# Residual of four groups by TensorE from diagonal products in a binary ResNet block on eight cores

## The chip, the cores and the metric

One Trainium2 chip, all eight of its cores. Each core computes 32 of the 256 output channels for all 32 images. No data passes between cores. The metric is the device time of the slowest core in microseconds. The TensorE clock is shown in the profile as the granted share of full speed.

## The reference

The input is x, 32 images of 256 channels of 28x28. Two layers follow each other:

```python
a1 = binary_activation(x, alpha_a1, beta_a1)          # a sign, in effect
out = batchnorm(conv3x3(a1, binarize_weight(w1)), g1, b1)
out = maxout(out + x, pos1, neg1)                     # pos*relu(v) - neg*relu(-v)
x1 = out
a2 = binary_activation(out, alpha_a2, beta_a2)
out = batchnorm(conv3x3(a2, binarize_weight(w2)), g2, b2)
out = maxout(out + x1, pos2, neg2)
```

Batch norm takes mean and variance over images and pixels. The residual of the second layer is x1 = pos1*relu(v) - neg1*relu(-v), which equals neg1*v + (pos1 - neg1)*relu(v), with v = normalized first convolution plus x.

## The kernel before, in words

Every core computes the first convolution for all 256 channels (the second layer needs all of them) and the second one for its own 32. Four images make a group (`QUAD`), and there are eight groups; a group's 4 x 32 own channels fill the 128 partitions.

**First stage, to about 255 us.** Convolution one, image by image, into `conv` as int16, with its statistics.

**Second stage, 265 to 398 us.** A loop over m (image m, with 12 more steps behind the 32 images; L1204 ff. on VectorE) holds the order of each engine by hand. For image m and both channel halves o, TensorE adds the border terms by a small matmul (`spread`, L510) and for o = 1 the input by an fp32 matmul (`finish_input`, L573); VectorE normalizes out of PSUM into `late` (`normalize`, L1068). GpSimd adds the input of half 0 (`add_input`, L1366). ScalarE takes two signs of each half (`signs2`, L780 and L782), VectorE takes the larger of them (`larger_sign`, L1081), for image m - 3. Images reach ScalarE in order, and `signs2(m)` waits for `larger_sign(m - 2)`. In every fourth image VectorE adds the input in PSUM itself (`add_upper`, L1076).

SP stores the own 32 channels of v, partitions 0 to 31 of `late`, into `x1(g)`, the buffer in which the four images of group g stand one below the other (L410). Step and group of an image are `g, step = (m - START) // QUAD, (m - START) % QUAD` with START = 6. At step 0 VectorE makes the residual of the group: `own_branch(g)` (L1087), relu(v) times `own_bend` = pos1 - neg1 into a spare buffer, and `own_maxout(g)` (L1091), v times neg1 plus that, in place. Then it copies channel sums (L1102), copies the convolution of the group before out of PSUM (`copy_z2`, L1096, step 2) and takes its statistics (`statistics2`, L1119, step 3).

TensorE computes the second convolution of a group in units spread over the steps (`products2`, L602), its channel sums (L496) and its border terms (`spread2`, L616 and L618). The banks `z2_bank` turn over: the next group's may be written once VectorE has copied them.

**The last sums, 398 to 414 us.** The second convolution of the last two groups, TensorE nearly alone.

**Final pass.** When all statistics are in, TensorE adds them over the four partition blocks (L681) and VectorE works out `scale2`, `bias2` and `linbias2` in a chain of small operations (L1129 to L1138). The output of a group is bend2 * relu(n + bias2) + (neg2 * n + linbias2), with n = scale2 * z2 + x1. The groups 0 to 4 (`ON_VECTOR`) have n from VectorE (L1238); 5, 6 and 7 (`ON_PE`) from TensorE, by two fp32 products for each half: `diagonal` (the identity times scale2) with z2, and the identity with x1 (L688, L689), 12 calls in all. ScalarE makes the relu (L867) and the line (L869); the line of groups 1, 3, 4 is made by GpSimd (L1396). VectorE joins them (L1244), two groups behind (`AHEAD`), and SP stores (L413). All engines take the groups from 0 to 7:

```python
for g in ON_PE:
    pe.wait_ge(z2_copied, QUADS if g == QUADS - 1 else g + 1)
    pe.wait_ge(x1_ready, g + 1)
    for r in range(2):
        to, part = final_banks(g)[:, r, 0:TILE], slice(TILE * r, TILE * r + TILE)
        nc.tensor.matmul(to, diagonal, z2(g)[:, part], start=True, stop=False)
        last = nc.tensor.matmul(to, ident32, x1(g)[:, part], start=False, stop=True)
    last.then_inc(on_pe_done, 1)
```

The buffer `w1t` holds the second sign of `signs2` until the last `larger_sign`, and `diagonal` afterwards.

Of the kernel before, what the change touches and what calls it, by code (L numbers as in the profile page):

```python
# [16 lines left out]
IMAGES, CHANNELS, SIDE = 32, 256, 28  # L17
# [6 lines left out]
TILE = ROWS * SIDE  # L24
# [23 lines left out]

SIGN2_AT = (1, 2, 3)

ON_PE = [5, 6, 7]

ON_VECTOR = [g for g in range(QUADS) if g not in ON_PE]

LINE_BY_POOL = [1, 3, 4]

AHEAD = 2

# [23 lines left out]
def binary_resnet_block(nc, x, w1, w2, params, ident16, rows16, const32, out):  # L82
# [5 lines left out]
    with ctx:  # L88
# [148 lines left out]

        diagonal = w1t[:, 0:256].bitcast(fp32)

        def final_banks(g):  # L240

            return prod[:, {5: 2, 6: 0, 7: 1}[g], :, :]

        def box_row(j):

# [79 lines left out]
        final_ready = sem("final_ready")  # L325
        normal_ready = sem("normal_ready")
        relu_ready = sem("relu_ready")
        out_ready = sem("out_ready")
        out_stored = sem("out_stored")

# [26 lines left out]
        @block.sync  # L357
        def _(sp):
            part = FAN // W1_PARTS

            def load_x(n):
                sp.dma_start(xs[:, n % X_SLOTS, :, :].rearrange("p o f -> p (o f)"), x[n]).then_inc(
                    x_loaded[n % X_SLOTS], 16)

            def load_half(m, o):

                sp.dma_start(xs[:, m % X_SLOTS, o, :], x[m, :, o * PIX:(o + 1) * PIX]).then_inc(
                    half_loaded[o][m % X_SLOTS], 16)

            for o in range(HALVES):  # L370
                for c in range(W1_PARTS):
                    sp.dma_start(wraw[:, o, c * part:(c + 1) * part],
                                 w1[o * 128:(o + 1) * 128, c * part:(c + 1) * part]).then_inc(w1_loaded[o][c], 16)
            for k in range(X_SLOTS):
                load_x(k)
            sp.dma_start(w2raw, w2).then_inc(w2_loaded, 16)
            sp.dma_start(masks[:, :, :].rearrange("p a b -> p (a b)"), rows16[:, 128:128 + TILE].bitcast(fp16)).then_inc(masks_loaded, 16)
            sp.dma_start(place[:, :, 0, :], rows16[:, 128 + TILE:].bitcast(bf16).rearrange(
                "p (j m) -> p j m", j=QUAD)).then_inc(ones_loaded, 16)
            for k in range(X_SLOTS, IMAGES):  # L380

                sp.wait_ge(q_ready, k - X_SLOTS + 1)
                load_x(k)
            sp.wait_ge(q_ready, IMAGES)
            for m in range(X_SLOTS):
                for o in (1, 0):
                    load_half(m, o)

            sp.wait_ge(stat_term, IMAGES)
            sp.wait_ge(box_edged, QUADS)  # L390
            for at, lo, hi in mask_rows:
                end = at + hi - lo
                one = rows16[at:end, 128:128 + TILE].bitcast(fp16).rearrange("p (g f) -> p g f", g=1)
                sp.dma_start(box[at:end, :, :], one.to_broadcast([hi - lo, QUADS, TILE])).then_inc(mask_rows_loaded, 16)
            for m in range(IMAGES):
                g, j = m // QUAD, m % QUAD

                for o in (1, 0):
                    if o == 0:
                        sp.wait_ge(x_added, m + 1)  # L400
                    elif upper_by_vector(m):
                        sp.wait_ge(upper_added, m // QUAD + 1)
                    else:
                        sp.wait_ge(fin_term, 2 * m + 2)
                    if m + X_SLOTS < IMAGES:
                        load_half(m + X_SLOTS, o)


                sp.wait_ge(fin_used, 2 * (QUAD * g + 1) + 2)
                sp.dma_start(x1(g)[OWN * j:OWN * j + OWN, :], late[0:OWN, m % V_SLOTS, 0, :]).then_inc(own_moved[j], 16)  # L410
            for g in range(QUADS):
                sp.wait_ge(out_ready, g + 1)
                sp.dma_start(out[g], x1(g)).then_inc(out_stored, 16)  # L413
            sp.wait_ge(out_stored, 16 * QUADS)

        @block.tensor
        def _(pe):
# [259 lines left out]
                if step == 3 and 0 <= g < QUADS:  # L677
                    products2(g, range(12, 16))

            pe.wait_ge(both_ready, 1)  # L680
            nc.tensor.matmul(prod[:, 0, 0, 0:2], comb, both2, start=True, stop=True).then_inc(total_ready, 1)  # L681
            pe.wait_ge(diagonal_ready, 1)
            for g in ON_PE:
                pe.wait_ge(z2_copied, QUADS if g == QUADS - 1 else g + 1)
                pe.wait_ge(x1_ready, g + 1)
                for r in range(2):
                    to, part = final_banks(g)[:, r, 0:TILE], slice(TILE * r, TILE * r + TILE)
                    nc.tensor.matmul(to, diagonal, z2(g)[:, part], start=True, stop=False)  # L688
                    last = nc.tensor.matmul(to, ident32, x1(g)[:, part], start=False, stop=True)  # L689
                last.then_inc(on_pe_done, 1)  # L690

        @block.scalar
        def _(act):
# [155 lines left out]

            for m in range(IMAGES):  # L850
                signs2(m)
            act.wait_ge(z2_stat, QUADS)
            for r in range(2):
                last = nc.scalar.activation(z2(QUADS - 1)[:, TILE * r:TILE * r + TILE], z2_bank(QUADS - 1, r)[:, 0:TILE],
# [1 line left out]
            last.then_inc(z2_copied, 1)  # L856
            take_root(3, root[:, 0:1], t[0][:, 0:1])
            act.wait_ge(final_ready, 1)
            for g in range(QUADS):
                if g in ON_VECTOR:  # L860
                    act.wait_ge(normal_ready, ON_VECTOR.index(g) + 1)
                    bend_in, bend_to, line_to = z2(g), spare(g, 1), spare(g, 0)
                else:
                    act.wait_ge(on_pe_done, ON_PE.index(g) + 1)
                    bend_in = final_banks(g)[:, :, 0:TILE]
                    bend_to, line_to = (spare(g, k).rearrange("p (r c) -> p r c", r=2) for k in (1, 0))
                last = nc.scalar.activation(bend_to, bend_in, ACT.Relu, bias=bias2)  # L867
                if g not in LINE_BY_POOL:
                    last = nc.scalar.activation(line_to, bend_in, ACT.Identity, bias=linbias2, scale=lin2)  # L869
                last.then_inc(relu_ready, 1)  # L870

        @block.vector
        def _(dve):
# [210 lines left out]
            def own_branch(g):  # L1084
                for j in range(QUAD):
                    dve.wait_ge(own_moved[j], 16 * (g + 1))
                ts(spare(g, 0), x1(g), 0.0, own_bend, ALU.max, ALU.mult).then_inc(straight_ready, 1)  # L1087

            def own_maxout(g):
                dve.wait_ge(straight_ready, g + 1)  # L1090
                stt(x1(g), x1(g), own_neg, spare(g, 0), ALU.mult, ALU.add).then_inc(x1_ready, 1)  # L1091

            def copy_z2(g):
# [29 lines left out]
            def norm_coefficients2():  # L1123
                dve.wait_ge(z2_stat, QUADS)
                link(nc.vector.bn_aggr(mv2, zst[:, :, :, :].rearrange("p g r s -> p (g r s)")))  # L1125
                copy(both2[:, 0:1], mv2[:, 0:1])
                stt(both2[:, 1:2], mv2[:, 0:1], mv2[:, 0:1], mv2[:, 1:2], ALU.mult, ALU.add).then_inc(both_ready, 1)
                dve.wait_ge(total_ready, 1)
                link(copy(tot2, prod[:, 0, 0, 0:2]))  # L1129
                m2, e2 = tot2[:, 0:1], tot2[:, 1:2]  # L1130
                b, c = t[1][:, 0:1], t[2][:, 0:1]
                link(stt(b, m2, m2, e2, ALU.mult, ALU.subtract))
                link(ts(b, b, kk2_square, 0.0, ALU.mult, ALU.max))
                inverse_root(3, 1)
                link(tt(scale2, c, kk2_gain, ALU.mult))
                link(stt(nbias2, scale2, m2, prm[:, B2:B2 + 1], ALU.mult, ALU.subtract))
                ts(bias2, nbias2, -1.0, None, ALU.mult)
                ts(linbias2, nbias2, lin2, -1.0, ALU.mult, ALU.mult).then_inc(final_ready, 1)  # L1138
# [66 lines left out]
            for m in range(IMAGES + 3 * QUAD):  # L1205
# [2 lines left out]
                    larger_sign(m - 3)  # L1208
                if m < IMAGES:
                    normalize(m, 0)  # L1210
                if step == 0 and 0 <= g < QUADS:
                    own_branch(g)
                if step == 1 and 0 <= g < QUADS:
                    copy_channel_sums2(g)
# [8 lines left out]
                if m < IMAGES:  # L1223
                    if upper_by_vector(m):
                        dve.wait_ge(upper_added, m // QUAD + 1)
                    normalize(m, 1)
                if step == 0 and 0 <= g < QUADS:
                    own_maxout(g)
                if step == 3 and 0 <= g - 1 < QUADS and m >= IMAGES:
                    statistics2(g - 1)  # L1230
            norm_coefficients2()
            ts(diagonal, ident32, scale2, None, ALU.mult).then_inc(diagonal_ready, 1)
            for k in range(QUADS + AHEAD):
                if k < len(ON_VECTOR):
                    g = ON_VECTOR[k]
                    dve.wait_ge(z2_copied, g + 1)
                    dve.wait_ge(x1_ready, g + 1)
                    stt(z2(g), z2(g), scale2, x1(g), ALU.mult, ALU.add).then_inc(normal_ready, 1)  # L1238
                if k >= AHEAD:
                    g = k - AHEAD  # L1240
                    dve.wait_ge(relu_ready, g + 1)
                    if g in LINE_BY_POOL:
                        dve.wait_ge(line_ready, LINE_BY_POOL.index(g) + 1)
                    stt(x1(g), spare(g, 1), bend2, spare(g, 0), ALU.mult, ALU.add).then_inc(out_ready, 1)  # L1244
# [232 lines left out]
```

## Time and profile before

| | |
|---|---|
| median of 3 runs | 437.97 us (437.56 to 438.49) |
| the profiled execution | 438.6 us, its span 436.8 us on core 3 |
| spans of the eight cores | 433.6 to 436.8 us |
| VectorE busy | 394.5 us, 90% of the span |
| TensorE busy | 366.1 us, 84% |
| ScalarE busy | 349.4 us, 80% |
| GpSimd busy | 157.9 us, 36% |
| mean granted TensorE clock | 0.946 to 0.956 |

Times in the rows are microseconds from the start of core 3's span. The profiled time exceeds the span by 1.8 us, what lies around the first and the last instruction. Engines are written PE (TensorE), DVE (VectorE), ACT (ScalarE), POOL (GpSimd), SP (SyncE). A number in a row behind the start is a duration; operations of one engine overlap by about 0.1 us, so costs are also read from start to start.

### The profile page before, as it was taken

How to read it: one execution, taken by the hardware profiler on the slowest of the kernel's cores; microseconds unless marked ns; L12 is line 12 of the kernel's file. 1: busy time of each engine (PE TensorE's matmuls, PEld its weight loads, DVE VectorE, ACT ScalarE, POOL GpSimd, SP SyncE). 2: the span in 40 equal slices, each digit the busy share in tenths (PEclk: the TensorE clock that was granted, in tenths of full speed). 3: DMA queues.
4: the chain of work that ended last, by engine and by line, in shares of the span. 5: the costliest groups of instructions: out<-in, count | busy, mean ns of one | idle time of the engine just before them, and what ended most of it. 6: DMA issues, size and time to landing. Idle time of an engine off the chain costs nothing. (4 is left out here: it accounts for less than half of the span.)

```text
span 436.8 us, 8402 instructions; the slowest of 8 cores (433.6 to 436.8 us)
## 1 busy us (share of the span) xinstructions
PE 366.1 (84%) x3233; PEld 188.2 (43%) x3233; DVE 394.5 (90%) x620; ACT 349.4 (80%) x463; POOL 157.9 (36%) x184
## 2 busy tenths in 40 slices
PE   0189899899999999999999624879989989898963
PEld 0045445455555554545545312234444444444431
DVE  4579989999999999999999987599999999999686
ACT  1898988789899998989977435889889899899055
POOL 7005730440400304006052404437566475565022
PEclk9999989999999999999999965589999999999968
DMA  7978232424334233232070023767867768650006
GB/s 207 341 199 289 83 140 75 147 75 148 94 129 149 95 127 136 91 144 75 2 221 2 1 31 83 248 186 223 251 186 231 216 173 257 210 164 21 2 37 257
DMA packets 19293, 62.75 MB, mean 144 GB/s; under 512 B 3206, under 2 KB 4022, under 8 KB 19126
## 3 DMA queue, kind: packets, MB, share of 16 engines
q1 hardware_dynamic: 18678, 61.92, 44.6%
q8 instruction: 25, 0.41, 0.4%
q10 hardware_dynamic: 576, 0.30, 0.3%
q14 instruction: 14, 0.11, 0.1%
HBM read 55.79 MB, written 3.21 MB: 135 GB/s over the span
## 5 line engine op out<-in xcount | busy, mean ns | idle before, releaser
L558 PE MATMUL prod<-q,w1t 128*128 128x392 f16 (+3 forms) x1152 | 199.2, 330 | 0.7 <-ACT w1t L802 0.7
L558 PEld LDWEIGHTS prod<-q,w1t 128*128 128x128 f16 x1152 | 109.7, 98 | 83.5 <-issue 12.4
L1366 POOL TENSOR_TENSOR late<-late,xs 128x784 f32<-128x784 f32 x32 | 61.3, 1914 | 72.7 <-DVE late L1068 72.7
L780 ACT ACTIVATE q<-late,small 128x784 f16<-128x784 f32 x64 | 66.4, 1037 | 15.5 <-DVE q L1081 7.2
L1068 DVE SCALAR_TENSOR_TENSOR late<-conv,small,prod 128x784 f32<-128x784 int16 x64 | 64.9, 1020 | 8.2 <-PE prod L510 8.1
L743 ACT ACTIVATE late<-late 128x784 f32<-128x784 f32 x64 | 54.7, 855 | 18.2 <-DVE late L987 17.6
L987 DVE SCALAR_TENSOR_TENSOR late<-term,small,conv 128x784 f32<-128x784 f32 x60 | 61.7, 1028 | 6.4 <-PE term L510 6.4
L782 ACT ACTIVATE w1t<-late,small 128x784 f16<-128x784 f32 x64 | 65.9, 1029 | 0.0
L980 DVE TENSOR_TENSOR conv<-conv,late 128x1568 int16<-128x1568 int16 x64 | 65.0, 1015 | 0.1
L972 DVE SCALAR_TENSOR_TENSOR late<-late,prod 128x784 int16<-128x784 int16 x64 | 61.7, 964 | 2.9 <-ACT late L738 2.7
L738 ACT ACTIVATE late<-prod 128x784 int16<-128x784 f32 x64 | 52.5, 820 | 10.8 <-PE prod L558 10.6
L1281 POOL TENSOR_TENSOR vert<-sums 128x420 f16<-128x420 f16 x8 | 7.2, 906 | 144.4 <-ACT sums L762 144.4
L702 ACT ACTIVATE q<-xs,small 128x1568 f16<-128x1568 f32 x32 | 54.0, 1689 | 0.0
L573 PE MATMUL prod<-xs,c 128*128 128x392 f32 x96 | 44.2, 589 | 9.7 <-DVE late L1068 9.0
L602 PE MATMUL prod<-q,w2t 128*32 128x378 f16 (+3 forms) x792 | 37.7, 327 | 1.5 <-DVE conv L1096 1.5
L1081 DVE TENSOR_TENSOR q<-q,w1t 128x1568 f16<-128x1568 f16 x32 | 37.0, 1155 | 0.5 <-ACT w1t L782 0.5
L972 DVE SCALAR_TENSOR_TENSOR conv<-conv,prod 128x784 int16<-128x784 int16 x32 | 30.9, 966 | 0.3 <-ACT conv L738 0.3
L738 ACT ACTIVATE conv<-prod 128x784 int16<-128x784 f32 x32 | 26.1, 815 | 5.8 <-PE prod L558 5.3
L573 PEld LDWEIGHTS prod<-xs,c 128*128 128x128 f32 x96 | 18.7, 217 | 27.5 <-DVE late L1068 16.6
L510 PE MATMUL prod<-box,place 64*128 64x392 f16 x132 | 23.7, 369 | 7.8 <-DVE late L1068 4.0
L602 PEld LDWEIGHTS prod<-q,w2t 128*32 128x32 f16 x792 | 19.1, 96 | 14.7 <-issue 3.3
L510 PEld LDWEIGHTS prod<-box,place 64*128 64x128 bf16 x132 | 6.1, 95 | 35.4 <-issue 19.4
(222 smaller groups left out, 384.0 us busy)
## 6 DMA issues: line engine op xcount, KB each, us to landing
xs<-x SPq DMA_DIRECT2D x32, 784.0 KB, 4.4
xs<-x SPq DMA_DIRECT2D x64, 392.0 KB, 4.8
conv<-late SPq DMA_DIRECT2D x32, 98.0 KB, 4.3
out<-conv SPq DMA_DIRECT2D x8, 392.0 KB, 2.8
conv<-w SPq DMA_DIRECT2D x6, 384.0 KB, 9.0
conv<-w SPq DMA_DIRECT2D x1, 1152.0 KB, 18.6
c<-const ACTq DMA_DIRECT2D x1, 192.0 KB, 10.9
box<-rows SPq DMA_DIRECT2D x2, 85.8 KB
```

The lines of the kernel that those rows point to most:

```text
L558: last = nc.tensor.matmul(prod[:, i, r, 0:TILE].rearrange(rc, c=SIDE)[:, part[0], part[1]], w1c[:, GROUP_CHUNKS * i + c, :], window(n, h, ...
L573: nc.tensor.matmul(prod[:, 1, r, 0:TILE], ident32, xs[:, m % X_SLOTS, 1, TILE * r:TILE * r + TILE], start=True, stop=False)
L602: last = nc.tensor.matmul(z2_bank(g, r)[OWN * j:OWN * j + OWN, 0:TILE].rearrange(rc, c=SIDE)[:, part[0], part[1]], w2t[:, h, tap, :], wind ...
L738: nc.scalar.activation(to.rearrange("p (r c) -> p r c", r=2), prod[:, i, :, 0:TILE], ACT.Copy, scale=1.0 / PACK).then_inc(upper_ready, 1)
L743: nc.scalar.activation(z[:, o, :], z[:, o, :], ACT.Square, accum_out=zsq[:, o, n:n + 1]).then_inc(squared, 1)
L780: nc.scalar.activation(inner(m)[:, o, :, :], late[:, slot, o, :].rearrange(rc, c=SIDE), ACT.Sign, bias=bias_sign[:, o:o + 1], scale=scale_ ...
L782: last = nc.scalar.activation(other_sign[:, m % 2, o * PIX:(o + 1) * PIX], late[:, slot, o, :], ACT.Sign, bias=bias_sign[:, o:o + 1], scal ...
L972: stt(to.rearrange("p (r c) -> p r c", r=2), up.rearrange("p (r c) -> p r c", r=2), -PACK, prod[:, i, :, 0:TILE], ALU.mult, ALU.add).then_ ...
L980: tt(whole, whole, hl[:, n % 2, i - 1, :, :].rearrange("p o f -> p (o f)"), ALU.add).then_inc(ready, 1)
L987: stt(z[:, o, :].rearrange("p (r c) -> p r c", r=2), stat_bank(n)[:, :, 0:TILE], boxval[:, o:o + 1], conv[:, n, o, :].rearrange("p (r c) - ...
L1068: stt(late[:, slot, o, :].rearrange("p (r c) -> p r c", r=2), conv[:, m, o, :].rearrange("p (r c) -> p r c", r=2), scale[:, o:o + 1], prod ...
L1366: tt(late[:, slot, 0, :], late[:, slot, 0, :], xs[:, m % X_SLOTS, 0, :], ALU.add).then_inc(x_added, 1)
```

## The change

The residual of groups 3 to 6 is no longer made by VectorE in the second stage. After the last signs ScalarE writes relu(v) of these groups into their spare buffers. VectorE makes two more diagonal matrices, the identity times neg1 and times pos1 - neg1, once the sign buffer is free. At the end TensorE sums three products for each half of these groups: neg1 with v, pos1 - neg1 with relu(v), scale2 with z2, 24 calls instead of 12. The first two don't need the statistics and stand partly ahead of and around the totals' matmul, which moves to another bank. Groups 0, 1, 2 and 7 stay with VectorE, GpSimd makes the lines of 1, 2 and 7, and ScalarE, VectorE and SP take the groups in the order 0, 1, 3, 2, 4, 7, 5, 6.

```diff
-ON_PE = [5, 6, 7]
-ON_VECTOR = [g for g in range(QUADS) if g not in ON_PE]
-LINE_BY_POOL = [1, 3, 4]
+ON_PE = [3, 4, 5, 6]
+ON_VECTOR = [0, 1, 2, 7]
+FINAL_ORDER = [0, 1, 3, 2, 4, 7, 5, 6]
+LINE_BY_POOL = [1, 2, 7]
...
+        neg_diagonal, bend_diagonal = w1t[:, 256:512].bitcast(fp32), w1t[:, 512:768].bitcast(fp32)
         def final_banks(g):
-            return prod[:, {5: 2, 6: 0, 7: 1}[g], :, :]
+            return {3: prod[:, 0, :, :], 4: prod[:, 2, :, :], 5: term, 6: prod[:, 1, :, :]}[g]
...
-            for g in range(QUADS):
-                sp.wait_ge(out_ready, g + 1)
+            for g in FINAL_ORDER:
+                sp.wait_ge(out_ready, FINAL_ORDER.index(g) + 1)
                 sp.dma_start(out[g], x1(g)).then_inc(out_stored, 16)
...
-            pe.wait_ge(both_ready, 1)
-            nc.tensor.matmul(prod[:, 0, 0, 0:2], comb, both2, start=True, stop=True).then_inc(total_ready, 1)
-            pe.wait_ge(diagonal_ready, 1)
+            def residual(g, slopes, of, start=False):
+                for r in range(2):
+                    nc.tensor.matmul(final_banks(g)[:, r, 0:TILE], slopes, of[:, TILE * r:TILE * r + TILE],
+                                     start=start, stop=False)
+            pe.wait_ge(slopes_made, 1)
+            pe.wait_ge(own_bent, len(ON_PE))
             for g in ON_PE:
-                ...
+                if g == ON_PE[-1]:
+                    pe.wait_ge(total_used, 1)
+                    pe.wait_ge(diagonal_ready, 1)
+                residual(g, neg_diagonal, x1(g), start=True)
+                if g == ON_PE[0]:
+                    pe.wait_ge(both_ready, 1)
+                    nc.tensor.matmul(prod[:, 1, 1, 0:2], comb, both2, start=True, stop=True).then_inc(total_ready, 1)
+                residual(g, bend_diagonal, spare(g, 1))
+                if g == ON_PE[1]:
+                    pe.wait_ge(z2_copied, QUADS)
+                if g == ON_PE[2]:
+                    pe.wait_ge(diagonal_ready, 1)
+                for done in (ON_PE[0:3] if g == ON_PE[2] else ON_PE[3:] if g == ON_PE[3] else []):
+                    for r in range(2):
+                        last = nc.tensor.matmul(final_banks(done)[:, r, 0:TILE], diagonal,
+                                                z2(done)[:, TILE * r:TILE * r + TILE], start=False, stop=True)
+                    last.then_inc(on_pe_done, 1)
...
             for m in range(IMAGES):
                 signs2(m)
+            for g in ON_PE:
+                for j in range(QUAD):
+                    act.wait_ge(own_moved[j], 16 * (g + 1))
+                nc.scalar.activation(spare(g, 1), x1(g), ACT.Relu).then_inc(own_bent, 1)
             act.wait_ge(z2_stat, QUADS)
...
-            for g in range(QUADS):
+            for g in FINAL_ORDER:
                 if g in ON_VECTOR:
                     act.wait_ge(normal_ready, ON_VECTOR.index(g) + 1)
...
+            def make_slopes():
+                dve.wait_ge(q2_ready, IMAGES)
+                ts(neg_diagonal, ident32, own_neg, None, ALU.mult)
+                ts(bend_diagonal, ident32, own_bend, None, ALU.mult).then_inc(slopes_made, 1)
...
-                if step == 0 and 0 <= g < QUADS:
+                if step == 0 and g in ON_VECTOR:
                     own_branch(g)
...
-                if step == 0 and 0 <= g < QUADS:
+                if step == 0 and g in ON_VECTOR:
                     own_maxout(g)
+                if m == IMAGES + 2:
+                    make_slopes()
...
                 if k >= AHEAD:
-                    g = k - AHEAD
-                    dve.wait_ge(relu_ready, g + 1)
+                    g = FINAL_ORDER[k - AHEAD]
+                    dve.wait_ge(relu_ready, k - AHEAD + 1)
```

## Rows read from the trace of the kernel before

**Rows 1.** Windows: busy us (xinstructions) of PE, PEld, DVE, ACT, POOL; PEclk, DMA share, GB/s

```profile
352.00:370.00 18.00, 16.79 (x245) 7.75 (x241) 18.00 (x22) 16.15 (x18) 10.90 (x7) 1.00 0.72 215
...
406.00:415.00 9.00, 8.06 (x168) 4.18 (x160) 5.66 (x11) 0.29 (x1) 0.00 (x0) 1.00 0.01 2
415.00:437.00 22.00, 10.97 (x26) 5.95 (x26) 16.54 (x30) 12.28 (x16) 6.02 (x3) 0.78 0.37 146
```

**Rows 2.** Waits of TensorE, 340 to 415 us: us in total, times, longest

```profile
PE prod L573 <- DVE late L1068: 3.3, 3, 1.1
PE prod L602 <- DVE conv L1096: 1.5, 1, 1.5
```

**Rows 3.** Timeline of VectorE, second stage: start, us, operation

```profile
358.24 0.62 DVE L1087 TENSOR_SCALAR conv<-conv,small 128x784 f32<-128x784 f32 x1
358.77 1.02 DVE L1068 SCALAR_TENSOR_TENSOR late<-conv,small,prod 128x784 f32<-128x784 int16 x1
359.71 1.69 DVE L1091 SCALAR_TENSOR_TENSOR conv<-conv,prm 128x784 f32<-128x784 f32 x1
361.33 0.96 DVE L1081 TENSOR_TENSOR q<-q,w1t 128x1568 f16<-128x1568 f16 x1
...
364.60 1.47 DVE L1081 TENSOR_TENSOR q<-q,w1t 128x1568 f16<-128x1568 f16 x1
...
375.39 0.62 DVE L1087 TENSOR_SCALAR conv<-conv,small 128x784 f32<-128x784 f32 x1
...
405.94 1.04 DVE L1091 SCALAR_TENSOR_TENSOR conv<-conv,prm 128x784 f32<-128x784 f32 x1
```

**Rows 4.** Timeline of GpSimd, the same stretch

```profile
358.48 2.09 POOL L1366 TENSOR_TENSOR late<-late,xs 128x784 f32<-128x784 f32 x1 [1.94 <-DVE late L1068]
363.38 1.86 POOL L1366 TENSOR_TENSOR late<-late,xs 128x784 f32<-128x784 f32 x1 [2.80 <-DVE late L1068]
```

**Rows 5.** Timeline of ScalarE: its first operation after the last signs

```profile
414.71 0.50 ACT L854 ACTIVATE conv<-term 128x392 f32<-128x392 f32 x1 [10.35 <-DVE zst L1119]
```

**Rows 6.** The chain that ended last, second convolution and totals: start, us, what

```profile
401.42 3.12 PE prod L602 x67
...
413.90 0.18 PE prod L618
...
415.66 0.40 PE prod L681 x2
```

**Rows 7.** Windows of 1 us, columns as in rows 1

```profile
417.00:418.00 1.00, 0.00 (x0) 0.00 (x0) 0.62 (x4) 0.17 (x1) 0.00 (x0) 0.56 0.00 0
...
424.00:425.00 1.00, 1.00 (x4) 0.58 (x4) 1.00 (x2) 1.00 (x2) 0.45 (x1) 1.00 0.65 257
```

**Rows 8.** Timeline of TensorE, final pass (a call is two instructions)

```profile
419.03 1.68 PE L688 MATMUL prod<-conv,w1t 128*128 128x392 f32 x2 [2.98 <-DVE w1t L1232]
...
425.50 0.82 PE L688 MATMUL prod<-conv,w1t 128*128 128x392 f32 x2
426.16 0.82 PE L689 MATMUL prod<-conv,c 128*128 128x392 f32 x2
```

**Rows 9.** Timeline of ScalarE, final pass

```profile
420.01 0.95 ACT L867 ACTIVATE conv<-conv,small 128x784 f32<-128x784 f32 x1 [2.84 <-DVE conv L1238]
420.87 1.03 ACT L869 ACTIVATE conv<-conv,small,prm 128x784 f32<-128x784 f32 x1
421.80 1.78 ACT L867 ACTIVATE conv<-conv,small 128x784 f32<-128x784 f32 x2
...
427.23 0.90 ACT L867 ACTIVATE conv<-prod,small 128x784 f32<-128x784 f32 x1
...
428.92 0.91 ACT L867 ACTIVATE conv<-prod,small 128x784 f32<-128x784 f32 x1
```

**Rows 10.** Timeline of VectorE, the last five outputs

```profile
428.09 5.47 DVE L1244 SCALAR_TENSOR_TENSOR conv<-conv,small 128x784 f32<-128x784 f32 x5 [0.81 <-POOL conv L1396]
```

**Rows 11.** The output stores (L413): from issue to landing

```profile
DMA to landing us min/median/max: 2.4/2.8/3.1
```

More of the change, by code:

```diff
@@ L327, in binary_resnet_block @@
         relu_ready = sem("relu_ready")
+        slopes_made = sem("slopes_made")
+        own_bent = sem("own_bent")
+        total_used = sem("total_used")
         out_ready = sem("out_ready")
@@ L678, in _ @@
                     products2(g, range(12, 16))
-            pe.wait_ge(both_ready, 1)
-            nc.tensor.matmul(prod[:, 0, 0, 0:2], comb, both2, start=True, stop=True).then_inc(total_ready, 1)
-            pe.wait_ge(diagonal_ready, 1)
-            for g in ON_PE:
[L684 to L690, printed above, removed]
+            def residual(g, slopes, of, start=False):
[4 more added lines that the diff above has]
+            pe.wait_ge(own_bent, len(ON_PE))
+            for g in ON_PE:
+                if g == ON_PE[-1]:
[15 more added lines that the diff above has]
+                    last.then_inc(on_pe_done, 1)
         @block.scalar
@@ L1087, in own_branch @@
                 ts(spare(g, 0), x1(g), 0.0, own_bend, ALU.max, ALU.mult).then_inc(straight_ready, 1)
+            def make_slopes():
+                dve.wait_ge(q2_ready, IMAGES)
+                ts(neg_diagonal, ident32, own_neg, None, ALU.mult)
+                ts(bend_diagonal, ident32, own_bend, None, ALU.mult).then_inc(slopes_made, 1)
             def own_maxout(g):
-                dve.wait_ge(straight_ready, g + 1)
+                dve.wait_ge(straight_ready, ON_VECTOR.index(g) + 1)
                 stt(x1(g), x1(g), own_neg, spare(g, 0), ALU.mult, ALU.add).then_inc(x1_ready, 1)
@@ L1128, in norm_coefficients2 @@
                 dve.wait_ge(total_ready, 1)
-                link(copy(tot2, prod[:, 0, 0, 0:2]))
+                copy(tot2, prod[:, 1, 1, 0:2]).then_inc(total_used, 1)
+                dve.wait_ge(total_used, 1)
                 m2, e2 = tot2[:, 0:1], tot2[:, 1:2]
@@ L1236, in _ @@
                     dve.wait_ge(z2_copied, g + 1)
-                    dve.wait_ge(x1_ready, g + 1)
+                    dve.wait_ge(x1_ready, k + 1)
                     stt(z2(g), z2(g), scale2, x1(g), ALU.mult, ALU.add).then_inc(normal_ready, 1)
                 if k >= AHEAD:
-                    g = k - AHEAD
-                    dve.wait_ge(relu_ready, g + 1)
+                    g = FINAL_ORDER[k - AHEAD]
+                    dve.wait_ge(relu_ready, k - AHEAD + 1)
                     if g in LINE_BY_POOL:
```

## The prediction

> **What bounds the kernel now.** I read the windows first. In the second convolution's stage, which runs to 398 us, VectorE is busy for all of an 18 us window, TensorE for 16.8, ScalarE for 16.2, GpSimd for 10.9 [rows 1]: VectorE is the bound, with TensorE close behind. From 406 to 415 us TensorE is busy 8.06 of 9 us and ScalarE only 0.29; in the last 22 us VectorE (16.5) and ScalarE (12.3) lead [rows 1]. Then TensorE's waits: from 340 to 415 us it waits three times for a normalization of VectorE (L1068), 1.1 us each, and once for the copy of z2 (L1096), 1.5 us; together 4.8 us, its only stalls worth a row [rows 2]. So three limits follow each other: VectorE to 398 us, TensorE until the last sum at 414.1 us, where the chain runs through its matmuls from 401.4 us [rows 6], and then the final pass.
>
> One group of four images takes 375.39 - 358.24 = 17.15 us on VectorE [rows 3]. TensorE has 17.15 - 1.1 = 16.05 us of work in it [rows 2, 3]. ScalarE, with 16 sign passes to a group, is idle for 18 - 16.15 = 1.85 us of the window [rows 1].
>
> **Removed from VectorE.** For groups 3 to 6, at images 18, 22, 26 and 30, `own_branch` (L1087) and `own_maxout` (L1091) go. From start to start they take 358.77 - 358.24 = 0.53 and 361.33 - 359.71 = 1.62 us, 2.15 together [rows 3]. Not all of it is work. `own_maxout` lasts 1.69 us here and 1.04 at 405.94 us, where GpSimd has nothing left to do [rows 3]. It ends at 361.40, and GpSimd's addition that it collides with at 360.57; the `larger_sign` that ends at 366.07 follows an addition that ended at 365.24 [rows 3, 4]. Both end 0.83 us after GpSimd does. So VectorE waited for GpSimd to finish, and the operation that now comes next, `larger_sign`, will do that waiting. The Trainium skill, SBUF — State Buffer, in its list on reading the diagram of the ports, says that VectorE with two inputs in SBUF and GpSimd hold the shared pair exclusively, one instruction at a time; by that rule, the trace agrees, the change saves VectorE some 1.5 us a group, where without it 2.15 would be saved.
>
> The sum by the rows: 0.53 + 0.94 = 1.47 us is surely free (0.94 is what L1068 and L1091 cost unhindered, 359.71 - 358.77 [rows 3]); 0.68 moves to `larger_sign` where it still meets the addition. I followed one group through with these starts. Without `own_branch` the normalization behind it is bound by its spread matmul and starts only 0.4 us earlier. `larger_sign` then ends about 1.0 us earlier, held by GpSimd. At the end of the group the normalization for which TensorE waits comes about 1.0 us earlier, and the 1.1 us stall is nearly closed. TensorE then runs back to back, so a group can't gain more than 1.1 plus scraps of 0.1. VectorE gains another 0.9 to 1.0 in each group after the first. I take 1.0 for each of the three stalls, 3.0, and another 1.0 from group 6: it comes before the 1.5 us wait for the copy of z2, which falls to about 0.5. **Second stage: -4.0 us.** Its bounds are -2.0, if half of each saving goes in collisions with GpSimd, and -5.1, if all of 4.8 and 0.3 in gaps vanishes.
>
> What is late next? ScalarE's idle time of some 1.8 us a group [rows 1] falls to 0.8, and nothing else. From 401.4 us on the chain is TensorE's own work [rows 6] and moves forward as a block. GpSimd's 10.9 us [rows 1] don't come near. SP's 32 stores of own slices into x1 stay as they are; VectorE's wait for them goes in these four groups and comes back on ScalarE, behind the last signs.
>
> **Added to ScalarE.** Four Relu passes of 128x784 behind the last signs, 0.86 us from start to start [rows 9], 3.5 us. Its queue is empty there: its next operation, the copy of the last z2, comes after 10.35 us of idleness [rows 5]. A table load, should Relu after Sign need one, would be hidden there too. Cost 0; without that gap it would be 3.5.
>
> **Added to VectorE.** `make_slopes`, two scalings of a 128x128 tile, ahead of the copy of the last channel sums. Each is below the 0.62 us of the same operation on 128x784 [rows 3], so both below 1.2; I estimate 0.5. From 406 to 415 us VectorE is idle for 9 - 5.66 = 3.3 us, waiting for TensorE [rows 1], and that hides them. Cost 0, at most 1.2 if that cover were gone.
>
> **The final pass** I count in the clock of before, then shift it by the -4.0. TensorE's last sum ends at 414.08, its tiny matmul of the totals comes at 415.66 [rows 6]. That one now has two calls of residual(3) ahead of it from 414.08. An fp32 call of 128x392 takes 426.16 - 425.50 = 0.66 us at full clock [rows 8], so they are over at 415.5: 0, at most +0.1. After it, from 416.0 us, come 2 calls for group 3, 4 for group 4 and 4 for group 5, then 2 for group 3's z2: 12 x 0.66 = 7.9, so group 3 is ready at about 424.0 us. `diagonal` was ready by 419.03 [rows 8].
>
> ScalarE begins the pass at 420.01 [rows 9]. In the new order it makes 0 (two passes, 0.86 and 0.93 from start to start), 1 (one), and stands before group 3 at 420.01 + 0.86 + 0.93 + 0.85 = 422.65 [rows 9]. **A new wait of 1.35 us.** Behind it stand group 2, which was ready, and everything else. Then 3 (1.69 for a pair on PSUM, 428.92 - 427.23 [rows 9]), 2 (0.86), 4 (1.69), 7 (0.86), 5 (1.69), 6 (1.69 and 0.15 of tail) end at 432.65. TensorE's last six calls end at 430.5, and group 6 is wanted at 430.8: just in time. VectorE's last output follows, 1.0 us, to 433.7, where it ended at 433.56 [rows 10]: +0.15. VectorE has 12 passes instead of 13 and GpSimd three as before, so it waits more than once and is not the bound.
>
> One gain is left. Before, the last five outputs left VectorE at one a pass (5.47 us for five [rows 10]), and a store was in flight when the next came: landing took 2.4 us at least and 3.1 at most [rows 11]. Now the last store comes 1.7 us after the one before and should be near 2.5: -0.6. I take the whole final pass at -0.4, between +0.5 (no gain in the store, more waiting) and -0.7.
>
> **Sum:** -4.0 - 0.4 = -4.4 us. The profiled execution took 438.6 us with a span of 436.8; the median of the runs is 437.97, 0.6 below. I expect a span of 432.4 and a profiled time of 434.2, and a median of 437.97 - 4.4 = 433.6 us.
>
> **Rivals.** *Collisions eat it.* VectorE is freed but meets GpSimd's addition more often, as GpSimd starts right behind each first normalization. Each group gives 0.5 instead of 1.0: -2.0 - 0.4, 435.6 us. For it: 0.83 us after every addition is lost whenever VectorE comes early. Against it: the addition's place moves forward with VectorE.
>
> *TensorE's clock, the slower side.* Between 417 and 418 us, three after TensorE's last sum, the granted clock fell from full to half (mean 0.56), and it was back at 1.00 at 424, five after TensorE resumed at 419 [rows 6, 7, 8]. TensorE now bears the pass: if it were at the lower of its levels (1.2 GHz) from 416.0 on, its 22 calls of 1.31 us would end at 444.8, and the end would be some 14 us later, 447.6 us with the rest of the sum (14 - 0.6 - 4.0 = +9.6). It decides above some 8 us at the lower level, as each of them loses 0.5; with the five us of before it loses 2.4, and the result is 436.0. Against it: no gap longer than 0.3 us is left ahead of these calls, where before there were 1.6 and 3.0 [rows 6, 8]. The clock outlasted the first of those.
>
> *The change does nothing there.* If another engine kept the stage at 17.15 us, only the final pass would be left, 437.6 to 438.1. ScalarE's 1.85 us of idleness and TensorE's stalls speak against it; both name VectorE.
>
> *TensorE back to back everywhere:* -5.1 - 0.6, 432.3 us, the good end of my own case.
>
> **Chances.** Forecast with its good end 0.62; collisions 0.22; clock 0.09, of which 0.04 at 436 and 0.05 above 438.9; nothing 0.07. A measurement of this kernel can tell about 0.2%, 0.9 us, from no change. Faster by more: 0.62 + 0.22 + 0.04 = 0.88. Within: 0.06. Slower: 0.06, with a little of the last case. The range goes from 432.0 (below the good end by the scatter of the runs) to 436.3, past the collisions and the short loss of clock.
>
> **What would show it.** Right: L1087 and L1091 four times each; groups 4 to 6 start 16.1 us apart; TensorE's waits for L1068 after 340 us below 1 us in sum, and that for L1096 about 0.5; `larger_sign` longer than 1.4 us where `own_maxout` stood; the totals' matmul at 411.7; granted clock 1.00 from there on; ScalarE waiting about 1.3 us for TensorE in the third place of the final pass. Wrong: groups still 17 us apart (collisions), PEclk 0.5 in the last slices, or TensorE stalled elsewhere in the group as ScalarE becomes late with its signs.

## The result and the profile after

The changed kernel takes 433.1 us (median of 4 runs, 432.54 to 434.0), the one before 438.04 beside it. The ratio is 0.9893, interval 0.9874 to 0.9912: 4.7 us faster, 3.9 to 5.5. Timed again beside the last experiment it was 433.57 us, ratio 0.9881 (0.9864 to 0.9897). Forecast was 433.6.

The changed kernel's span was 431.3 us on core 4; the eight spans went from 427.9 to 431.3. Lines have moved: L1068 is now L1094, L1081 is L1107, L573 is L580, L602 is L609, L1096 is L1127, L1366 is L1400, L1244 is L1278, L867 is L893.

Two cores of two runs don't reach the second stage at the same time, so each part of the end is measured from a mark of its own: the first from the start of `own_branch` of group 2 (the last place where both kernels are alike) to the start of the last statistics (L1119, now L1150), the second from there to the end of the last output on VectorE, the third from there to the end of the span. These are differences of starts and ends in the timelines, each the median of eight cores; in these two runs the first two spread by some 0.1 us over the cores.

| us | before | after | difference | predicted |
|---|---|---|---|---|
| group 2's mark to the last statistics | 90.20 | 85.81 | -4.4 | -4.0 |
| last statistics to the last output | 19.46 | 19.64 | +0.18 | +0.15 |
| last output to the end of the span | 3.24 | 2.85 | -0.4 | -0.6 |
| sum | | | -4.6 | -4.4 |

The changed profiled run also reached the mark 0.25 us earlier (321.95 against 322.20 in the median; single cores lie up to 3.2 us apart), where the two kernels run the same code; that is no part of the change.

The windows of the changed kernel, one inside the second stage, one over the last sums, one over the rest, with the columns of [rows 1]:

```profile
350.00:368.00 18.00, 17.82 (x274) 8.43 (x266) 17.91 (x21) 17.20 (x19) 11.38 (x8) 1.00 0.76 227
400.60:409.60 9.00, 9.00 (x171) 4.80 (x163) 6.03 (x13) 1.62 (x3) 0.00 (x0) 1.00 0.01 2
409.60:431.30 21.70, 15.49 (x48) 8.50 (x46) 16.26 (x29) 12.05 (x16) 6.61 (x3) 0.98 0.38 149
```

TensorE, ScalarE and GpSimd do more in 18 us than in [rows 1]: 17.8 instead of 16.8, 17.2 instead of 16.2, 11.4 instead of 10.9. VectorE is still full, with less to do: part of its busy time is waiting inside an operation. TensorE's waits, 340 to 430 us:

```profile
PE prod L580 <- DVE late L1094: 0.5, 3, 0.2
PE prod L609 <- DVE conv L1127: 0.4, 1, 0.4
```

They were 3.3 in three and 1.5 in one [rows 2]. What VectorE waits for is in its timeline, here with the two operations that stand where `own_branch` and `own_maxout` stood [rows 3], in two groups one behind the other:

```profile
355.11 2.14 DVE L1094 SCALAR_TENSOR_TENSOR late<-conv,small,prod 128x784 f32<-128x784 int16 x2
357.17 1.83 DVE L1107 TENSOR_TENSOR q<-q,w1t 128x1568 f16<-128x1568 f16 x1
...
371.17 2.13 DVE L1094 SCALAR_TENSOR_TENSOR late<-conv,small,prod 128x784 f32<-128x784 int16 x2
373.22 1.85 DVE L1107 TENSOR_TENSOR q<-q,w1t 128x1568 f16<-128x1568 f16 x1
```

and GpSimd's addition beside the first pair:

```profile
356.30 1.87 POOL L1400 TENSOR_TENSOR late<-late,xs 128x784 f32<-128x784 f32 x1 [1.94 <-DVE late L1094]
```

`larger_sign` takes 1.83 us where it took 0.96, and ends at 359.00, 0.83 us after GpSimd's 358.17, the same 0.83 as in [rows 3, 4]. The groups are 373.22 - 357.17 = 16.05 us apart. GpSimd's addition itself takes 1.87 instead of 2.09 [rows 4].

The chain that ended last, from the second convolution on (start, us, what):

```profile
395.95 3.12 PE prod L609 x59
...
408.44 0.18 PE prod L625
...
410.21 0.38 PE prod L702 x2
410.59 4.06 PE prod L690 x12
414.65 2.63 PE term L690 x8
417.28 1.33 PE prod L710 x4
418.64 0.92 ACT conv L893
...
427.26 1.03 DVE conv L1278
```

From the first of these rows to the end of the last sum it takes 408.62 - 395.95 = 12.67 us, and took 414.08 - 401.42 = 12.66 before [rows 6]: the block moved as a whole. Behind the totals (410.21) TensorE's products are now in the chain, until ScalarE gets group 3. The clock is whole there (windows of the changed kernel):

```profile
411.00:412.00 1.00, 1.00 (x5) 0.58 (x4) 0.64 (x5) 0.20 (x1) 0.00 (x0) 1.00 0.00 0
417.00:418.00 1.00, 1.00 (x4) 0.57 (x3) 1.00 (x2) 0.28 (x1) 1.00 (x2) 1.00 0.00 0
```

And ScalarE's new wait, 1.36 us, is in its timeline:

```profile
418.64 0.92 ACT L893 ACTIVATE conv<-prod,small 128x784 f32<-128x784 f32 x1 [1.36 <-PE prod L710]
```

### The profile page after: what moved, and what is told of

Read it like the earlier page. It is cut to its first block and busy times, and to the rows that moved or that the text cites. A ratio compares the mean times of both kernels' runs of the same rounds, so it can differ in the third digit from the quotient of the medians.

```text
span 431.3 us, 8445 instructions; the slowest of 8 cores (427.9 to 431.3 us)
## 1 busy us (share of the span) xinstructions
PE 369.6 (86%) x3257; PEld 191.1 (44%) x3257; DVE 391.8 (91%) x613; ACT 351.6 (82%) x467; POOL 158.1 (37%) x184
## 5 line engine op out<-in xcount | busy, mean ns | idle before, releaser
L1400 POOL TENSOR_TENSOR late<-late,xs 128x784 f32<-128x784 f32 x32 | 60.5, 1890 | 68.5 <-DVE late L1094 68.5
L802 ACT ACTIVATE q<-late,small 128x784 f16<-128x784 f32 x64 | 66.2, 1035 | 10.9 <-DVE q L1107 6.9
L1094 DVE SCALAR_TENSOR_TENSOR late<-conv,small,prod 128x784 f32<-128x784 int16 x64 | 64.9, 1020 | 6.2 <-PE prod L517 5.7
L580 PE MATMUL prod<-xs,c 128*128 128x392 f32 x96 | 41.9, 563 | 6.6 <-DVE late L1094 6.4
L1107 DVE TENSOR_TENSOR q<-q,w1t 128x1568 f16<-128x1568 f16 x32 | 42.1, 1317 | 0.5 <-ACT w1t L804 0.5
L609 PE MATMUL prod<-q,w2t 128*32 128x378 f16 (+3 forms) x792 | 37.7, 327 | 0.4 <-DVE conv L1127 0.4
L580 PEld LDWEIGHTS prod<-xs,c 128*128 128x128 f32 x96 | 17.8, 206 | 22.8 <-DVE late L1094 11.0
L609 PEld LDWEIGHTS prod<-q,w2t 128*32 128x32 f16 x792 | 19.1, 96 | 13.5 <-issue 3.9
## 6 DMA issues: line engine op xcount, KB each, us to landing
box<-rows SPq DMA_DIRECT2D x2, 85.8 KB
```

The costliest lines, as they stand in the source:

```text
L580: nc.tensor.matmul(prod[:, 1, r, 0:TILE], ident32, xs[:, m % X_SLOTS, 1, TILE * r:TILE * r + TILE], start=True, stop=False)
L609: last = nc.tensor.matmul(z2_bank(g, r)[OWN * j:OWN * j + OWN, 0:TILE].rearrange(rc, c=SIDE)[:, part[0], part[1]], w2t[:, h, tap, :], wind ...
L802: nc.scalar.activation(inner(m)[:, o, :, :], late[:, slot, o, :].rearrange(rc, c=SIDE), ACT.Sign, bias=bias_sign[:, o:o + 1], scale=scale_ ...
L1094: stt(late[:, slot, o, :].rearrange("p (r c) -> p r c", r=2), conv[:, m, o, :].rearrange("p (r c) -> p r c", r=2), scale[:, o:o + 1], prod ...
L1107: tt(inner(m), inner(m), other_sign[:, m % 2, :].rearrange("p (o r c) -> p o r c", o=HALVES, c=SIDE), ALU.max).then_inc(q2_ready, 1)
L1400: tt(late[:, slot, 0, :], late[:, slot, 0, :], xs[:, m % X_SLOTS, 0, :], ALU.add).then_inc(x_added, 1)
```

## The experiments

"Spacing" is the time between the copies of channel sums (L1102 in before) of groups 3 to 6, read on core 3; "stretch", "final pass" and "store" are the three parts of the table above. The runs come from several chips, on which the kernel before took 437.96 to 439.18 us, so medians are compared through the ratio to the one beside them. late_residual and the two small_add runs have two executions each.

| run | median us | ratio to before (interval) | spacing | stretch | final pass | store |
|---|---|---|---|---|---|---|
| before | 438.04 | | 17.16 | 90.20 | 19.46 | 3.24 |
| after | 433.1 | 0.9893 (0.9874 to 0.9912) | 16.06 | 85.81 | 19.64 | 2.85 |
| keep_both | 437.51 | 0.9989 (0.9979 to 0.9999) | 17.17 | 90.23 | 19.64 | 2.82 |
| keep_branch | profile alone | | 16.31 | 86.76 | 19.65 | 2.79 |
| keep_maxout | 436.68 | 0.9977 (0.9965 to 0.9988) | 16.94 | 89.32 | 19.65 | 2.96 |
| stage_only | 433.22 | 0.9886 (0.9866 to 0.9907) | 16.07 | 85.81 | 19.47 | 3.45 |
| late_residual | 440.64 | 1.0062 (1.0042 to 1.0082) | 16.06 | 85.82 | 26.76 | 2.81 |
| small_add_before | 429.1 | 0.9798 (0.9774 to 0.9823) | 16.00 | 84.82 | 19.47 | 3.27 |
| small_add_after | 430.05 | 0.982 (0.9801 to 0.984) | 16.00 | 84.30 | 19.65 | 2.91 |
| order | 432.68 | 0.9884 (0.9868 to 0.9901) | 16.07 | 85.82 | 19.45 | 2.93 |
| tail | 432.28 | 0.9867 (0.985 to 0.9883) | 16.07 | 85.81 | 19.20 | 2.85 |
| tail_more | 431.24 | 0.9839 (0.9824 to 0.9853) | 16.07 | | 19.18 | 2.91 |
| tail_order | 430.86 | 0.982 (0.9803 to 0.9838) | 16.07 | | 18.15 | 3.46 |

(The last two have no operation at the mark of the stretch. Of keep_branch only the profile is used.)

**The two halves of the change.** keep_both puts the operations back on VectorE, unread:

```diff
+                if step == 0 and g in ON_PE:
+                    ts(spare(g, 0), x1(g), 0.0, own_bend, ALU.max, ALU.mult).then_inc(unread_made, 1)
...
+                if step == 0 and g in ON_PE:
+                    stt(spare(g, 0), x1(g), own_neg, spare(g, 0), ALU.mult, ALU.add).then_inc(unread_made, 1)
```

> The changed kernel, but in the second stage VectorE still makes the two residual operations of groups 3 to 6, into a buffer that nobody reads. The final pass is the changed one. Theory (the gain of the second stage is VectorE's removed work): groups are 17.15 us apart again instead of 16.06, from group 2's first residual operation to the last statistics 90.2 us instead of 85.8, the final pass 19.65 as in the changed kernel; in all about 4.4 us slower than the changed kernel, 437.6, within 0.2% of the kernel before. Rival (the gain comes from something else that moved with the change, such as the waits for the own slices): it stays at 85.8 and near 433.

The stretch is back at 90.23, the median at 437.51. stage_only takes the opposite half, the kernel before with the operations left out:

```diff
-                if step == 0 and 0 <= g < QUADS:
+                if step == 0 and g in [0, 1, 2, 7]:
                     own_branch(g)
...
-                if step == 0 and 0 <= g < QUADS:
+                if step == 0 and g in [0, 1, 2, 7]:
                     own_maxout(g)
```

> The kernel before, with its own final pass; the residual's branch for groups 3 to 6 is left out altogether (their x1 stays the raw sum v), groups 0, 1, 2 and 7 as before. Theory: stretch 85.8 as in the changed kernel, final pass 19.46 as before, some 433.3 us. Rival (the new final pass carries part of the gain): clearly above 434.

(In it the residual of the four groups is missing from the output.) It came to 85.81 and 433.22 us. The removed VectorE work is the whole of the -4.4, and the new final pass carries none of it.

**Which of the two operations.** keep_branch and keep_maxout are keep_both with one of the two operations each; the second then reads v twice, since the branch that it would read is not made.

> The changed kernel with only the first of the two operations (0.53 us, scalar with one tensor input) kept on VectorE in groups 3 to 6, its result unread. Theory of the held port: it falls where VectorE would wait for GpSimd's addition anyway, so groups stay 16.06 to 16.15 us apart and the stretch at 85.8 to 86.2. Rival (VectorE is simply full in the changed kernel): each group costs 0.4 to 0.5 more, 16.5 us, stretch 87.5 to 88.

> The changed kernel with only the second operation (two tensor inputs, 0.94 us unhindered) kept on VectorE in groups 3 to 6, its result unread. Theory of the held port: it waits for GpSimd's addition in larger_sign's place, which then adds its own 0.9 behind it, so the groups are 17.1 us apart and nearly all of the gain is gone, stretch 89.9 to 90.2. Rival (work adds up: 17.15 less the 0.53 of the other operation, TensorE's 16.05 being below): 16.6 us, stretch about 88.

Neither theory had the first: 16.31, a cost of 0.25 us a group, half of what the operation takes. Its timelines, VectorE and then GpSimd, say why:

```profile
357.11 0.62 DVE L1250 TENSOR_SCALAR conv<-conv,small 128x784 f32<-128x784 f32 x1
...
358.59 1.71 DVE L1109 TENSOR_TENSOR q<-q,w1t 128x1568 f16<-128x1568 f16 x1
```

```profile
357.36 2.10 POOL L1406 TENSOR_TENSOR late<-late,xs 128x784 f32<-128x784 f32 x1 [1.95 <-DVE late L1096]
```

The addition takes 2.10 instead of 1.87, and `larger_sign` again ends 0.84 after it (360.30 and 359.46). The scaling doesn't cost its own time, which the next wait would swallow; it costs the 0.23 us by which it holds GpSimd up. keep_maxout, 16.94, costs 0.88: nearer to the 17.1 of the held port than to 16.6, but its stretch of 89.32 lies outside both ranges (89.9 to 90.2, and 88). VectorE and then GpSimd:

```profile
358.02 1.82 DVE L1266 SCALAR_TENSOR_TENSOR conv<-conv,prm 128x784 f32<-128x784 f32 x1
359.77 0.96 DVE L1109 TENSOR_TENSOR q<-q,w1t 128x1568 f16<-128x1568 f16 x1
```

```profile
357.14 1.87 POOL L1406 TENSOR_TENSOR late<-late,xs 128x784 f32<-128x784 f32 x1 [1.94 <-DVE late L1096]
```

Now the residual operation ends 0.83 after the addition (359.84, 359.01) and `larger_sign` is back at 0.96. The wait goes to whichever comes first behind the addition; the operation's price is its unhindered 0.9. Together 0.25 + 0.88 = 1.13, where 1.10 was gained, though from start to start the two took 2.15 us.

The same prices stand on VectorE itself, between the normalizations ahead of these operations and behind them. On core 3, before and then after:

```profile
357.29 1.02 DVE L1068 SCALAR_TENSOR_TENSOR late<-conv,small,prod 128x784 f32<-128x784 int16 x1
362.22 1.02 DVE L1068 SCALAR_TENSOR_TENSOR late<-conv,small,prod 128x784 f32<-128x784 int16 x1
```

```profile
354.65 2.14 DVE L1094 SCALAR_TENSOR_TENSOR late<-conv,small,prod 128x784 f32<-128x784 int16 x2
358.45 1.02 DVE L1094 SCALAR_TENSOR_TENSOR late<-conv,small,prod 128x784 f32<-128x784 int16 x1
```

That is 4.93 us and 3.80 us, 1.13 less; keep_branch has 4.05 there (355.14 to 359.19), keep_maxout 4.70 (355.95 to 360.65).

**Without the collisions.** small_add_before and small_add_after leave out 27 of the 28 pixel rows of GpSimd's addition:

```diff
-                tt(late[:, slot, 0, :], late[:, slot, 0, :], xs[:, m % X_SLOTS, 0, :], ALU.add).then_inc(x_added, 1)
+                tt(late[:, slot, 0, 0:SIDE], late[:, slot, 0, 0:SIDE], xs[:, m % X_SLOTS, 0, 0:SIDE],
+                   ALU.add).then_inc(x_added, 1)
```

> The kernel before, but GpSimd adds the input of half 0 only for the first of 28 pixel rows; the rest of that addition is left out. Theory of the held port: VectorE's larger_sign and own_maxout fall to 0.97 and 1.03 us everywhere, VectorE needs below 16 us a group and TensorE becomes the bound at 16.05: stretch 85.8 to 86.0 with the residual still on VectorE, total about 4.5 to 6 us less than before (earlier groups gain too). Rival (the operations are long by themselves): groups stay 17.15 us apart.

> The changed kernel with the same part of GpSimd's addition left out. If TensorE is the bound of the stage now: groups 3 to 6 stay 16.0 us apart, its three short stalls of 0.17 vanish, stretch 85.3 to 85.7; only the groups before gain, 1 to 2 us. If VectorE is still the bound: groups below 15.8 us apart.

In the kernel before, groups 3 to 6 are 16.0 us apart with both operations still on VectorE, and none is long any more:

```profile
354.22 1.03 DVE L1091 SCALAR_TENSOR_TENSOR conv<-conv,prm 128x784 f32<-128x784 f32 x1
355.16 0.97 DVE L1081 TENSOR_TENSOR q<-q,w1t 128x1568 f16<-128x1568 f16 x1
```

429.1 us, below the changed kernel. The same cut in the changed kernel gives 430.05 (with two executions each, the two can't be ranked) and the same 16.00 between its groups. Windows of small_add_before (core 1) and small_add_after (core 6), with the columns of [rows 1]:

```profile
338.00:354.00 16.00, 15.89 (x232) 7.40 (x228) 15.92 (x21) 15.15 (x17) 2.82 (x6) 1.00 0.67 225
```

```profile
338.00:354.00 16.00, 15.89 (x232) 7.41 (x224) 14.79 (x19) 15.04 (x18) 2.60 (x6) 1.00 0.75 228
```

In the second VectorE has 1.1 us less to do and the pace stays the same, with TensorE busy for 15.89 of 16 us. So 16.0 is TensorE's floor, which the changed kernel nearly touches (16.06), and with the collisions gone the residual on VectorE costs nothing between these groups. Both stretches fell by 1.0 more than expected (84.82 for 85.8 to 86.0, 84.30 for 85.3 to 85.7). In both, 0.67 of it lies right behind the mark, where `own_maxout` of group 2 no longer waits (4.25 us from the mark to the next copy of channel sums, 4.92 before), which the expectations had forgotten. That the addition is also lighter work for GpSimd can't be told from the released port by these runs.

**The clock.** late_residual puts the totals first and waits for `diagonal` ahead of all 24 calls:

```diff
             pe.wait_ge(own_bent, len(ON_PE))
+            pe.wait_ge(both_ready, 1)
+            nc.tensor.matmul(prod[:, 1, 1, 0:2], comb, both2, start=True, stop=True).then_inc(total_ready, 1)
+            pe.wait_ge(diagonal_ready, 1)
             for g in ON_PE:
```

> The changed kernel, but TensorE makes the totals' matmul first and waits for the diagonal of scale2 before any of its 24 calls, as the kernel before did. Theory of the clock: the clock falls as before, some 5 us of calls go at half pace; group 3 is ready 16.8 us after the last statistics begin instead of 10.0, the final pass takes 26.4 us instead of 19.65, +6.8. Rival (the early start counts, the clock doesn't): calls at full pace from the start, ready at 14.3, +4.3 us.

The final pass takes 26.76 us (25.8 to 27.0 over the cores), +7.1 against 6.8 and 4.3. With the 4.3 that the expectation works out for the late start alone, the clock's share is some 2.8, an estimate. Windows, on core 5:

```profile
412.00:413.00 1.00, 0.00 (x0) 0.00 (x0) 0.62 (x5) 0.17 (x1) 0.00 (x0) 1.00 0.00 0
413.00:414.00 1.00, 0.00 (x0) 0.00 (x0) 0.90 (x7) 0.00 (x0) 0.00 (x0) 0.50 0.00 0
...
420.00:421.00 1.00, 1.00 (x5) 0.58 (x4) 0.98 (x1) 0.00 (x0) 1.00 (x2) 1.00 0.46 167
```

The clock is at half (1.2 GHz) when the calls begin at 414.0 and whole at 420; in the changed kernel it never fell before TensorE's last call. Placed so, the same products make the kernel slower than the one before by 0.6%. The Trainium skill, TensorE: Matmul & The Clock Gate, under "What's actually happening", has the throttled clock as the default state, which activity releases; the traces agree: in both kernels where TensorE stood waiting ahead of its calls the clock had fallen to half before they began ([rows 7, 8] and the windows above), and it came back under them.

**The final pass.** order puts the groups of VectorE first:

```diff
-FINAL_ORDER = [0, 1, 3, 2, 4, 7, 5, 6]
+FINAL_ORDER = [0, 1, 2, 7, 3, 4, 5, 6]
```

> The changed kernel with the final order 0, 1, 2, 7, 3, 4, 5, 6, so that ScalarE has the groups of VectorE ahead of the first one of TensorE. Theory: ScalarE's wait of 1.4 us for group 3 is gone, but group 6 is ready at TensorE's pace 16.55 us after the last statistics begin, and the pass ends 2.8 us after that: 19.4 us instead of 19.65, a gain of 0.2 us that a timing hardly shows. Rival (ScalarE is the bound): 18.3 us, 1.3 us less. Other rival: VectorE, now waiting for GpSimd's lines early, ends later than 19.65.

19.45: the wait for group 3 is gone and TensorE ends the pass, as foreseen (ScalarE now waits 0.91 us for VectorE's sum of group 7 instead); 432.68 us is no more than a hint beside 433.1.

tail makes group 3's residual on VectorE between the last statistics:

```diff
+                else:
+                    own_branch(MADE[-1])
                 for r in range(2):
+                    if g == QUADS - 1 and r:
+                        own_maxout(MADE[-1])
```

> As order, and the residual of group 3 is made by VectorE after all, in its idle time between the last statistics (before and after those of the last group's first half), so TensorE has 20 calls behind the totals instead of 22. Theory (TensorE's calls end the pass): they end 15.1 us after the last statistics begin, ScalarE is never held up, 17.1, and the pass takes 18.2 us instead of 19.65: 1.4 us less than the changed kernel. Rival (VectorE's 12 passes with GpSimd's three lines between them are as long): 19 us or more.

19.20: the rival has the number. But VectorE's passes were not as long by themselves: ScalarE waited 0.9 us for VectorE's sum of group 7, late behind a line of GpSimd, and tail_order below takes that wait away with the same passes.

tail_more also takes groups 1 and 2 from the second stage (ScalarE and GpSimd make them behind the last signs):

```diff
+            for k, g in enumerate(LATE_MADE):
+                nc.scalar.activation(spare(g, 1), x1(g), ACT.Relu).then_inc(own_bent, 1)
+                nc.scalar.activation(spare(g, 0), x1(g), ACT.Copy, scale=own_neg)
+                act.wait_ge(own_bent, len(BENT) + k + 1)
+                nc.scalar.activation(spare(g, 1), spare(g, 1), ACT.Copy, scale=own_bend).then_inc(terms_made, 1)
...
+                tt(x1(g), spare(g, 0), spare(g, 1), ALU.add).then_inc(late_made, 1)
```

> As tail, and groups 1 and 2 lose their residual operations in the second stage too: behind the last signs ScalarE makes the two terms (three passes a group) and GpSimd adds them. Theory of the stage (each group without its pair on VectorE is 16.06 us long instead of 17.15): two more groups gain 1.1 each, 2.0 us, the stretch behind the third group stays at 85.8 and the final pass at 18.2; 3.4 us less than the changed kernel, 429.7. Rival: the additions of GpSimd now hold the port while VectorE works on the last statistics, and 0.5 to 2 us come back there.

The first two spacings fell from 16.34 and 17.17 in tail to 15.24 and 16.06, 2.2 us together where 2.0 were expected; 431.24, 1.5 above the 429.7 forecast, 1.0 of it the final pass (19.18 for 18.2, as in tail), the rest not traced.

tail_order changes only the order, to 0, 1, 2, 3, 7, 4, 5, 6. after_again is the changed kernel beside it.

> As tail_more, with the final order 0, 1, 2, 3, 7, 4, 5, 6. In tail and tail_more ScalarE waited 0.9 us for VectorE's sum of group 7, which VectorE makes after its first output and after GpSimd has let go of the port; group 3, from TensorE, is ready by then (8.5 us after the last statistics begin, ScalarE free at 9.4). If that wait is what kept the pass at 19.2: 18.2 to 18.4 us, stretch and groups unchanged, 0.9 us less than tail_more. If VectorE's passes and the lines are the limit: 19 us again.

> The changed kernel unchanged, beside tail_order on the same chip: 433.1 us, final pass 19.65; tail_order should be 2.5 to 3 us below it.

The pass takes 18.15 us. 430.86 us beside 433.57 makes it 2.7 faster than the changed kernel and 1.8% faster than the one before. Against tail_more the pass is 1.03 shorter, but the last store takes 3.46 instead of 2.91, so some 0.5 is left; the ratios, 0.982 and 0.9839 from two chips, don't part the two kernels. VectorE's last outputs now come without a gap:

```profile
417.87 7.89 DVE L1300 SCALAR_TENSOR_TENSOR conv<-conv,small 128x784 f32<-128x784 f32 x7
```

## Why the prediction was right

*The bound.* VectorE held the second stage and TensorE stood close behind: keep_both and stage_only move the whole 4.4 us with two operations of VectorE, and the spacing came to 16.06, where 17.15 less TensorE's wait gives 16.05.

*The collision moves on.* Foreseen, and seen: `larger_sign` took over the wait, 0.83 us behind GpSimd as before. The step that failed here is the 1.47 us called surely free: VectorE's own way past the pair became 1.13 shorter, and keep_branch and keep_maxout price the pair at the same 1.13. The forecast did not suffer: it took the 1.0 us of the group followed through, and capped a group at TensorE's stall of 1.1. Here VectorE's true saving and what TensorE's floor allows (17.16 - 16.00 = 1.16) lie close together, which is luck: nothing in the sum shows the 1.47 to be too large. The prediction gave `own_branch` its 0.53; it was worth 0.25, and through GpSimd. The 2.09 of its addition in [rows 4] beside 1.86 in the next row had shown it.

*The size of the second stage.* This is the term that was mis-sized: -4.4 for -4.0. Each of the three spacings gave 1.09 and not 1.0, and group 6 gave 1.1 (1.5 to 0.4). TensorE's three stalls themselves fell from 3.3 to 0.5, 0.93 each, about the 1.0 that was taken; the remaining 0.16 of each group came from elsewhere, 0.11 of it from a gap ahead of later fp32 products that had no wait in its row (364.78 us in before). The prediction had named scraps of 0.1 and taken none.

*Cover.* ScalarE's four Relu and `make_slopes` cost nothing: the stretch of stage_only, which has neither, is the same 85.81.

*The final pass.* Predicted +0.15, measured +0.18, with a wait of 1.36 us for 1.35. The clock stayed whole; late_residual shows that this rival was real and what kept it away: the calls begin with no gap behind the last sum.

*The last store.* Predicted -0.6, measured -0.4. The reason holds in the runs: passes whose last outputs come one behind the other end 3.2 to 3.5 us after the last of them (before, stage_only, tail_order), those with gaps 2.8 to 3.0. The landing was 2.3 us at least and 2.6 at most here:

```profile
DMA to landing us min/median/max: 2.3/2.5/2.6
```

## What to carry to other kernels

An operation's duration on VectorE is not its price when GpSimd works beside it: ask which operation would do the waiting in its place, and whether GpSimd gets held up. Here 2.15 us of operations were worth 1.1, nearly down to the next engine's floor, and the kernel before reaches the same floor with all of the work in place once the collisions are gone. Work moved to TensorE at the end of a kernel should begin before its clock falls, on terms that need nothing of what the others still wait for; the same calls begun 5 us later cost 7 us, part of it the late start and part the clock.

## What had not been expected of the hardware

A scaling with one tensor input on VectorE (0.62 us, 128x784 fp32) lengthens a simultaneous GpSimd addition from 1.87 to 2.10 us, while operations of VectorE that wait for GpSimd end 0.83 or 0.84 us after it whichever they are: 0.97 us of fp16 maximum over 1568 columns, or 1.03 us of fp32 over 784.
